# Expert slots counted with scans, and one-hot rounds in another place with another share of engines

**Profile.** One profiled execution on the slowest core, in us unless ns is written; L12 is line 12 of the kernel. 1 busy time (PEld: TensorE's weight loads), 2 busy tenths in 40 slices (PEclk: granted clock), 3 DMA queues, 4 the chain that ended last, 5 costly groups with the idle time before them and its releaser, 6 DMA issues.

```text
span 1620.3 us, 23149 instructions
## 1 busy us (share of the span) xinstructions
PE 1410.9 (87%) x7885; PEld 812.9 (50%) x7886; DVE 1040.8 (64%) x1177; ACT 1151.0 (71%) x852; POOL 280.2 (17%) x249
## 2 busy tenths in 40 slices
PE   6879989898999899944798989999357999999996
PEld 5435545454544455523333434334246777777774
DVE  8665677878888966565356565668873445445443
ACT  5898998999999999727699998997712223222221
POOL 3132001100000100000000000000003555555453
PEclk9989999999999999977899999999779999999998
DMA  8994259999988486636689999883841222222222
GB/s 138 237 240 157 108 189 306 270 296 274 323 280 304 179 224 171 181 106 229 232 303 323 332 309 332 298 289 157 303 184 37 40 39 45 39 43 39 41 39 24
DMA packets 141646, 310.18 MB, mean 191 GB/s; under 512 B 67010, under 2 KB 108970, under 8 KB 125966
## 3 DMA queue, kind: packets, MB, share of 16 engines
q1 hardware_dynamic: 119471, 277.10, 47.7%
q0 software_dynamic: 21552, 31.96, 15.7%
q10 hardware_dynamic: 560, 0.27, 0.1%
HBM read 223.65 MB, written 127.12 MB: 216 GB/s over the span
## 4 chain that ended last, share of the span: by engine, by line
PE 52%; ACT 18%; DMA 13%; DVE 11%; issue 4%; SPq 2%; POOL 1%; DVEq 0%; POOLq 0%; ACTq 0%
PE ps L1331 25%; PE ps L1485 11%; PE ps L1497 9%; ACT ring L693 8%; ACT ring L699 8%; DMA mask<-in_adj_t 4%; DVE ring L928 3%; PE ps L1356 3%; DMA xc<-in_w 2%; DMA stage<-xw_scratch 2%; DMA w_scratch<-xc 1%; PE ps L1416 1%; DVE bnst L1024 1%; DVE hb L1219 1%; DMA e_scratch<-ring 1%
## 5 line engine op out<-in xcount | busy, mean ns | idle before, releaser
L928 DVE TENSOR_TENSOR ring<-ring,mask 128x3328 f32<-128x3328 f32 x156 | 564.2, 3622 | 249.2 <-ACT ring L699 249.1
L1331 PE MATMUL ps<-ring,stage 128*128 128x416 f32 x1664 | 604.7, 527 | 41.9 <-DVE ring L928 27.8
L693 ACT ACTIVATE ring<-f1b,f2h 128x1664 f32<-128x1664 f32 x312 | 506.5, 1669 | 45.6 <-PE ps L1356 22.0
L1331 PEld LDWEIGHTS ps<-ring,stage 128*128 128x128 f32 x1664 | 324.1, 196 | 322.1 <-issue 270.0
L699 ACT ACTIVATE ring<-ring 128x3328 f32<-128x3328 f32 x156 | 462.2, 2963 | 0.1
L1356 PE MATMUL ps<-ring,stage 128*64 128x416 f32 x1664 | 306.5, 523 | 36.3 <-DMA stage<-xw_scratch 27.7
L1497 PE MATMUL ps<-w2p,hp 128*128 x944 | 303.1, 326 | 0.9 <-DVE hp L1227 0.8
L1485 PE MATMUL ps<-xtp,w1p 128*128 128x128 f16 x2832 | 290.8, 221 | 10.1 <-DVE hb L1219 5.4
L1485 PEld LDWEIGHTS ps<-xtp,w1p 128*128 x2832 | 228.7, 98 | 79.0 <-issue 21.3
L1356 PEld LDWEIGHTS ps<-ring,stage 128*64 128x64 f32 x1664 | 121.8, 139 | 220.4 <-issue 181.4
L821 ACT ACTIVATE ysb<-ps,gate_of 128x256 f32<-128x256 f32 x59 | 27.9, 473 | 248.2 <-PE ps L1497 228.3
(11 more groups left out here) (171 smaller groups left out, 756.2 us busy)
## 6 DMA issues: line engine op xcount, KB each, us to landing
e_scratch<-ring SPq DMA_DIRECT2D x52, 1664.0 KB, 7.7
ring<-e_scratch SPq DMA_DIRECT2D x52, 1664.0 KB, 8.0
xc<-in_w SPq DMA_DIRECT2D x64, 256.0 KB, 6.7
w_scratch<-xc SPq DMA_DIRECT2D x64, 256.0 KB, 6.4
mask<-in_adj_t POOLq DMA_DIRECT2D x65, 208.0 KB, 8.6
f1b<-f_scratch SPq DMA_DIRECT2D x7, 1664.0 KB, 10.6
stage<-xw_scratch SPq DMA_DIRECT2D x182, 64.0 KB, 4.3
w1p<-w_scratch SPq DMA_DIRECT2D x8, 1024.0 KB, 8.1
```

The costliest lines, as they stand in the source:

```text
L693: nc.scalar.activation(slot[:, h * HALF:(h + 1) * HALF], f1b[:, gp % 2, h, :], ACT.Tanh, bias=f2h[:, t * H + (gp % 2) * 2 + h:t * H + (gp ...
L928: nc.vector.tensor_tensor(slot.rearrange("p (h n) -> p h n", h=2), slot.rearrange("p (h n) -> p h n", h=2), mask[:, t:t + 1, :].to_broadca ...
L1331: mm = nc.tensor.matmul(ps[:, h * NB + b, 0:BLK], stage[:, s, h * D:h * D + P], first_slot(g)[:, h * HALF + b * BLK:h * HALF + (b + 1) * BLK],
```

**Old kernel.**

| what | us |
|---|---|
| time, median of 3 runs (1618.04 to 1625.72) | 1618.81 |
| the profiled execution's own time | 1622.25 |
| its span in the profile | 1620.3 |
| TensorE busy | 1410.9 (87%) |
| ScalarE busy | 1151.0 (71%) |
| VectorE busy | 1040.8 (64%) |
| GpSimd busy | 280.2 (17%) |
| first two tiles transposed for the experts, start | 1221.05 and 1222.24 |

**Reference program.**

```python
logits = xt @ Wg + bg                       # xt: layernorm of 3327 rows of 256; 8 experts
probs = jax.nn.softmax(logits, axis=-1)
top_p, top_i = jax.lax.top_k(probs, TOP_K)  # TOP_K = 2
top_p = top_p / top_p.sum(axis=-1, keepdims=True)
combine = zeros((T, N_EXPERTS)).at[arange(T)[:, None], top_i].add(top_p)
h = jax.nn.relu(jnp.einsum('td,edf->etf', xt, W1) + b1[:, None, :])
y = jnp.einsum('etf,efd->etd', h, W2) + b2[:, None, :]
out = jnp.einsum('te,etd->td', combine, y)
```

**Change tried.**

- The sums over tiles and over experts are VectorE scans (`tensor_tensor_scan`) in place of ladders of shifted adds. `kept` is 1 but 0 at each expert's first tile, which starts the sum afresh there.
- The gate's exponential comes after the 17th normalised tile, not after the 7th, and VectorE takes its result after the hot matrices have been handed to TensorE.
- A round's product has two values for each slot, row and gate, not three: the flag of a filled slot is folded into the row number, from which NP was subtracted.
- Column one-hots of even rounds are made by VectorE, those of odd rounds by ScalarE (relu(1 - |place - count|)), each kind in one buffer.
- The one-hots lie in the part of `w2p` that later holds expert 2's second weights. These load after `map_ready`; the small load of `b2p` waits for `xn_stored`.
- The rounds come ahead of the packed expert numbers (`eids`) in VectorE's order.

```diff
-            tile_hot = sb("tile_hot", [P, 2, CHUNK, 3, S], F32, later)
-            col_hot = sb("col_hot", [P, 2, CHUNK, P], F32, later)
+        hots = w2p[:, 2 * WG + 1:3 * WG + 1, :].rearrange("p a c -> p (a c)").bitcast(F32)
+        col_hot = hots[:, 0:2 * CHUNK * P].rearrange("p (b c n) -> p b c n", b=2, c=CHUNK)
+        tile_hot = hots[:, 2 * CHUNK * P:2 * CHUNK * (P + 2 * S)].rearrange("p (b c a s) -> p b c a s", b=2, c=CHUNK, a=2)
+        chosen = hots[:, 0:2 * T * E].rearrange("p (k t e) -> p k t e", k=2, t=T)
+        kept = hots[:, 2 * T * E:3 * T * E]
...
             sp.wait_ge(lg_done, 1)
-            for e in (0, 1, 2):
-                load_w2(e)
+            load_w2(0)
+            load_w2(1)
             sp.wait_ge(map_ready, 1)
+            load_w2(2)
+            sp.wait_ge(xn_stored, 32)
             sp.dma_start(b2p[:, :], b2_dram).then_inc(b2_loaded, 16)
...
-                if t == T // 4:
+                if t == 16:
                     act.wait_ge(gate_in, 1)
                     nc.scalar.activation(gate[:, 1, :], gate[:, 0, :], ACT.Exp).then_inc(gate_exp, 1)
+            act.wait_ge(tri_made, 3)
+            act.wait_ge(place_ready, 1)
+            for c in range(1, PAIRS // CHUNK, 2):
+                if c >= 2:
+                    act.wait_ge(hots_used, c - 1)
+                for i in range(CHUNK):
+                    n = c * CHUNK + i
+                    nc.scalar.activation(col_hot[:, 1, i, :], count[:, :], ACT.Abs, scale=-1.0, bias=place[:, 0, n:n + 1]).then_inc(cols_apart, 1)
+                act.wait_ge(cols_apart, CHUNK * (c + 1) // 2)
+                nc.scalar.activation(col_hot[:, 1, :, :], col_hot[:, 1, :, :], ACT.Relu, scale=-1.0, bias=ones[:, 0:1]).then_inc(cols_made, 1)
...
-            cur, d = 0, 1
-            while d < T:
-                nc.vector.tensor_copy(pre[:, 1 - cur, 0:d, :], pre[:, cur, 0:d, :])
-                link(nc.vector.tensor_tensor(pre[:, 1 - cur, d:T, :], pre[:, cur, d:T, :], pre[:, cur, 0:T - d, :], ALU.add))
-                cur, d = 1 - cur, 2 * d
...
+            link(nc.vector.tensor_tensor_scan(ends[:, PAST, :], ones[:, 0:E], ends[:, TILES, :], 0.0, ALU.mult, ALU.add))
...
+            link(nc.vector.tensor_tensor_scan(firsts, kept, steps_in, 0.0, ALU.mult, ALU.add))
...
+            dve.sem_inc(place_ready, 1)
+            nodes = node[:, :, :].rearrange("p k t -> p (k t)")
+            link(nc.vector.tensor_tensor(vals[:, 0, :], nodes, place[:, 0, :], ALU.subtract))
+
+            for c in range(PAIRS // CHUNK):
+                part = slice(c * CHUNK, (c + 1) * CHUNK)
+                if c >= 2:
+                    dve.wait_ge(hots_used, c - 1)
+                if c % 2 == 0:
+                    nc.vector.tensor_tensor(col_hot[:, 0, :, :], spread(place[:, 0, part], P), over(count[:, :], P), ALU.is_equal)
+                if c:
+                    dve.wait_ge(hots_made, c)
+                link(nc.vector.tensor_tensor(in_tile, spread(place[:, 1, part], S), over(count[:, 0:S], S), ALU.is_equal))
+                nc.vector.tensor_tensor(tile_hot[:, c % 2, :, :, :], in_tile.rearrange("p c (a s) -> p c a s", a=1).to_broadcast([P, CHUNK, 2, S]),
+                                        vals[:, :, part].rearrange("p a (c s) -> p c a s", s=1).to_broadcast([P, CHUNK, 2, S]),
+                                        ALU.mult).then_inc(hots_made, 1)
+            dve.wait_ge(hots_used, PAIRS // CHUNK)
+            nc.vector.tensor_scalar(node_of[:, :], ps[:, 0, 0:S], spare[:, 0:1], None, ALU.add)
+            nc.vector.tensor_scalar(gate_of[:, :], ps[:, 0, S:2 * S], 1.0 / Y_SCALE, None, ALU.mult).then_inc(map_ready, 1)
...
-            dve.wait_ge(xn_stored, 32)
-            for c in range(PAIRS // CHUNK):
...
-                nc.vector.tensor_tensor(tile_hot[:, c % 2, :, 1, :], tile_hot[:, c % 2, :, 0, :], spread(nodes[:, part], S), ALU.mult)
-                nc.vector.tensor_tensor(tile_hot[:, c % 2, :, 2, :], tile_hot[:, c % 2, :, 0, :], spread(gates[:, part], S), ALU.mult).then_inc(hots_made, 1)
...
             for c in range(PAIRS // CHUNK):
                 pe.wait_ge(hots_made, c + 1)
+                if c % 2:
+                    pe.wait_ge(cols_made, (c + 1) // 2)
...
-                    last = nc.tensor.matmul(ps[:, 0, 0:3 * S], col_hot[:, c % 2, i, :],
+                    last = nc.tensor.matmul(ps[:, 0, 0:2 * S], col_hot[:, c % 2, i, :],
                                             tile_hot[:, c % 2, i, :, :].rearrange("p a s -> p (a s)"), start=(n == 0), stop=(n == PAIRS - 1))
```

More of the change, by code:

```diff
@@ L156, in build @@
             place = sb("place", [P, 2, 2 * T], F32, later)
-            spare = sb("spare", [P, 2], F32, later)
+            spare = sb("spare", [P, 1], F32, later)
             free = sb("free", [P, S], F32, later)
@@ L164, in build @@
             ones2 = sb("ones2", [2, P], F16, later)
-        with ExitStack() as later:
-            tile_hot = sb("tile_hot", [P, 2, CHUNK, 3, S], F32, later)
-            col_hot = sb("col_hot", [P, 2, CHUNK, P], F32, later)
-            assert 2 * CHUNK * (3 * S + P) <= 2 * NP
         ring = sb("ring", [P, SLOTS, NP])
@@ L247, in build @@
         xn_stored = sem("xn_stored")
+        place_ready = sem("place_ready")
+        cols_apart = sem("cols_apart")
+        cols_made = sem("cols_made")
         hots_made = sem("hots_made")
@@ L322, in build, with spread, over @@
         x_tm = x.rearrange("(t p) f -> p t f", p=P)
+        hots = w2p[:, 2 * WG + 1:3 * WG + 1, :].rearrange("p a c -> p (a c)").bitcast(F32)
[3 more added lines that the diff above has]
+        kept = hots[:, 2 * T * E:3 * T * E]
+        in_tile = hot[:, :, :, :].rearrange("p k t e -> p (k t e)")[:, 0:CHUNK * S].rearrange("p (c s) -> p c s", c=CHUNK)
+        vals = top[:, :, :].rearrange("p t e -> p (t e)")[:, 0:4 * T].rearrange("p (a n) -> p a n", a=2)
+        def spread(a, n):
+            return a.rearrange("p (c a) -> p c a", a=1).to_broadcast([P, CHUNK, n])
+        def over(a, n):
+            return a.rearrange("p (a n) -> p a n", a=1).to_broadcast([P, CHUNK, n])
         consts = [(vecs[:, :, :], vec),
@@ L629, in _ @@
             pool.wait_ge(tri_made, 3)
-            nc.gpsimd.tensor_scalar(spare[:, 0:1], node[:, 0, 0:1], float(NP), None, ALU.add).then_inc(small_free, 1)
-            pool.wait_ge(small_free, 5)
-            nc.gpsimd.tensor_scalar(spare[:, 1:2], spare[:, 0:1], -1.0, None, ALU.mult).then_inc(small_free, 1)
+            nc.gpsimd.tensor_scalar(spare[:, :], node[:, 0, 0:1], float(NP), None, ALU.add).then_inc(small_free, 1)
+            nc.gpsimd.memset(kept, 1.0).then_inc(small_free, 1)
+            pool.wait_ge(small_free, 6)
+            nc.gpsimd.tensor_scalar(node[:, :, :], node[:, :, :], float(-NP), None, ALU.add).then_inc(small_free, 1)
+            nc.gpsimd.memset(kept.rearrange("p (e t) -> p e t", e=E)[:, :, 0:1], 0.0).then_inc(small_free, 1)
             def gather(i):
@@ L1120, in _ @@
             nc.vector.tensor_copy(topf[:, :, :], topi[:, :, 0:2])
[L1121 to L1125, removed]
+            link(nc.vector.tensor_tensor(gate[:, 0, :], top[:, :, 1], top[:, :, 0], ALU.subtract))
+            dve.sem_inc(gate_in, 1)
             dve.wait_ge(tri_made, 3)
@@ L1131, in _ @@
             nc.vector.tensor_tensor(both[:, :, :], hot[:, 0, :, :], hot[:, 1, :, :], ALU.add).then_inc(hot_ready, 1)
+            dve.wait_ge(gate_exp, 1)
+            link(nc.vector.tensor_scalar(vals[:, 1, 0:T], gate[:, 1, :], 1.0, None, ALU.add))
+            link(nc.vector.reciprocal(vals[:, 1, 0:T], vals[:, 1, 0:T]))
+            link(nc.vector.tensor_tensor(vals[:, 1, T:2 * T], vals[:, 1, 0:T], gate[:, 1, :], ALU.mult))
             dve.wait_ge(pos_done, 1)
-            totals = ps[:, 5, 0:T * E].rearrange("p (t e) -> p t e", e=E)
-            ranks = ps[:, 4, 0:T * E].rearrange("p (t e) -> p t e", e=E)
-            link(nc.vector.tensor_copy(pre[:, 0, :, :], totals))
-            cur, d = 0, 1
-            while d < T:
-                nc.vector.tensor_copy(pre[:, 1 - cur, 0:d, :], pre[:, cur, 0:d, :])
-                link(nc.vector.tensor_tensor(pre[:, 1 - cur, d:T, :], pre[:, cur, d:T, :], pre[:, cur, 0:T - d, :], ALU.add))
-                cur, d = 1 - cur, 2 * d
-            TILES, SUM, FIRST = 0, 1, 3
+            totals = ps[:, 5, 0:T * E].rearrange("p (t e) -> p e t", e=E)
+            ranks = ps[:, 4, 0:T * E].rearrange("p (t e) -> p e t", e=E)
+            steps_in = pre[:, 0, :, :].rearrange("p t e -> p (t e)")
+            firsts = pre[:, 1, :, :].rearrange("p t e -> p (t e)")
+            into, first = (a.rearrange("p (e t) -> p e t", e=E) for a in (steps_in, firsts))
+            nc.vector.tensor_copy(into[:, :, 1:T], totals[:, :, 0:T - 1])
+            link(nc.vector.tensor_reduce(ends[:, 5, :], totals, mybir.AxisListType.X, ALU.add))
+            TILES, PAST, FIRST = 0, 1, 2
             full = ps[:, 3, 0:E * T].rearrange("p (e m) -> p e m", e=E)
@@ L1146, in _ @@
```

(20 more changed lines are left out.)

**Estimate beforehand.** A serial chain was taken to set the end: slot counting, row store, one-hots, TensorE sums, then the gather. Sum: 1618.8 - 8.2 - 4.5 - 2.4 + 2 = 1605.7 us, stated as 1606 us, range 1600 to 1612 us.

**Outcome.** The edit saved 0.93% of the run time.

The changed kernel took 1604.83 us (median of 5 runs, 1602.71 to 1607.47) against 1618.41 us for the kernel before (median of 5 runs, 1617.13 to 1625.72): 13.6 us less, ratio 0.9907, 95% interval 0.9885 to 0.9930. The profiled execution took 1604.83 us, its span was 1603.1 us.

A forecast was written before the change was run, and what follows sets the result against it.

The forecast's parts named there:

- all of the stretch, the counting of the slots with it, lay on the chain of waits: Kernel before, up to the map at 1216.97 us: counting, store wait, one-hots and sums set the end one after another.
- The rounds start when the slots are known, 8.2 us gained: Start of the one-hot rounds: about 1182.6 us, not 1190.8 us when the store lands; 8.2 us gained.
- The scans, and no more wait for the gates, 4.5 us gained: Slot counting, 1173.9 to 1182.6 us: scans replace two ladders and VectorE no longer waits for gates first; 4.5 us for both.
- The rounds last 23 us in place of 25.4 us: One-hot rounds: a pair costs 3.3 to 4 us against 3.9 us, so 23 us in place of 25.4 us.
- Expert 2's weights load after the map, 2 us lost: After the map: TensorE waits for all weights before its first tile; load lands in 4.7 us at best; 2 us charged.
- The strongest way to the other side: Rounds at TensorE's low clock, 5 us a pair, weight load 10.3 us: adds about 15 us, near 1621 us; slower 0.02.

**Why the prediction was right.**

The forecast was 1606 us, range 1600 to 1612 us; measured were 1604.83 us. The main cause of the gain is that the one-hot rounds no longer wait for the normalised rows to be stored, because the one-hots were moved out of the buffer that holds those rows. In the profiles the time from the known slots to the first one-hot fell from 8.29 us to 0.39 us, more than half of the 14.0 us by which the routing stretch (from the last step of the row statistics to the first matrix product of the experts) got shorter. With that wait alone put back into the changed kernel VectorE stood idle for 8.88 us and the kernel took 1615.2 us, ratio to the kernel before 0.9966 (0.9942 to 0.9991) against 0.9907 (0.9885 to 0.9930) without it.

The forecast also said that all of the stretch, the counting of the slots with it, lay on the chain of waits of the kernel before. The counting did not. The chain ran through ScalarE's last 19 tiles of normalised rows and their store, and the slots were known 8.29 us before that store let the rounds start:

```profile
1170.07 9.34 ACT ring L795 x19
```

So faster counting moves the end only because the wait is gone; the sum of the forecast allows for that, since it starts the rounds when the slots are known. The store itself was late because ScalarE stood still for 3.84 us in front of the gates' exponential, with those 19 tiles behind it:

```profile
1169.85 0.22 ACT L799 ACTIVATE gate<-gate 128x26 f32<-128x26 f32 x1 [3.84 <-DVE gate L1121]
```

The change puts the exponential behind the 17th tile, and ScalarE no longer waits there. With the wait for the store put back into the changed kernel, the store landed 3.3 us earlier than before, counted from the row statistics. So a part of the wait could have been saved without moving the one-hots; the old kernel with this step alone was not run.

- *The rounds start when the slots are known, 8.2 us gained.* Right, 7.90 us. It has two parts that the forecast put into one. Before, VectorE filled the first 3.5 us of the wait with packing the expert numbers and idled for 4.8 us. Moving the one-hots frees the idle time; the rest is gained because the packing was put behind the map (the finished list of which row and gate each slot has). With the packing alone put back ahead of the rounds the routing stretch was 3.3 us longer (once 0.7 us of a lower TensorE clock elsewhere is taken off) and the kernel took 1609.0 us. Behind the map the packing is hidden: it ended at 1202.3 us, the first tile was transposed at 1204.2 us.
- *The scans, and no more wait for the gates, 4.5 us gained.* A little too much. Counting the slots took 5.76 us in place of 8.70 us, and the hot matrices (which row chose which expert) no longer wait for the gates' exponential, 0.92 us: 3.9 us. Both are read from the traces; no run put the ladders of adds or the early exponential back alone. The scan over 208 elements took 0.59 us, where the addition of two tensors of as many elements took 0.37 us; for 8 elements a scan and a subtraction of two tensors both took 0.17 us, so the scan costs 2.1 ns for each further element ((0.59 - 0.17) / 200) and the plain instruction 1.0 ns. The Trainium skill says in "DVE: opcode table, instruction layouts, handler registers and perf-mode slots", section "Datapath and trigger behaviour", that the built-in `tensor_tensor_scan` runs at half throughput; the trace agrees. The product of the first slots with the hot matrices cost more than its size says as well, 0.98 us for 416 elements.
- *The rounds last 23 us in place of 25.4 us, since ScalarE and TensorE take turns on one buffer at 3.3 to 4 us for a pair of rounds (one with VectorE's columns, one with ScalarE's), against 3.9 us before.* The total is right, 23.12 us, and so are the turns: 3.33 us a pair, 2.04 us for ScalarE, 1.13 us for TensorE and the hand-overs between. The comparison is not. The 3.9 us were a mean over all 13 rounds with their slow start; later two rounds took 3.34 us before the change, too, as TensorE's products for the sixth and the twelfth round of the kernel before show, 10.02 us apart for six rounds:

```profile
1203.04 1.47 PE L1449 MATMUL ps<-tile_hot,col_hot 128*128 128x177 f32 x8 [0.20 <-DVE tile_hot L1201]
...
1213.06 1.47 PE L1449 MATMUL ps<-tile_hot,col_hot 128*128 128x177 f32 x8 [0.20 <-DVE tile_hot L1201]
```

  In the changed kernel the same two starts are 10.00 us apart (1186.36 and 1196.36 us). A pair got no shorter; the 2.3 us lie at the two ends, 1.1 us from the first one-hot to the sixth round's products (11.06 us in place of 12.18 us) and 1.1 us from the twelfth's to the end (2.06 us in place of 3.18 us). At the start TensorE's first two rounds took 3.78 us in place of 5.10 us at the low clock, and at the end the last round's products follow the twelfth's at once. That the total met the forecast is in part luck. Two runs bear out the turns. With a second buffer for ScalarE's columns ScalarE left the chain and the rounds fell to 21.51 us. With VectorE making all columns they lasted 22.88 us, so ScalarE's share as built gains nothing; what VectorE's rounds gain over those before, 2.5 us, comes from the rest: one product of two values in place of two products, and matrix products of 118 columns in place of 177. Which of these two weighs more was not tried.
- *Expert 2's weights load after the map, 2 us lost.* The way was right and the size too large: 1.00 us (7.35 us from the map to the first matrix product of the experts, 6.35 us before; 7.4 to 7.6 us in the four other runs with the late load). The forecast let TensorE wait for the weights. They landed at 1203.7 us, 4.9 us after their issue, but the first gathered rows landed at 1204.1 us, and it was these that the first transpose, at 1204.2 us, waited for. That gather took 4.3 us from issue to landing, with the load under way beside it, where the first gather took 3.0 us before. So the price came through the slower gather, with the weights 0.3 us behind as the next wait. That the load slows the gather is likely but not shown: no run moved the load alone. The packed expert numbers are not the cause, since with them put ahead of the rounds this piece took 7.37 us.
- *The strongest way to the other side, TensorE at the low clock through the rounds:* it did not happen; the low clock lasted only for the first rounds. The busy times by stretch of the changed kernel, with the granted clock behind the engines (1175.3 to 1183 us, the first rounds, and 1183 to 1198.4 us, the others):

```profile
core 0: us, PE busy (x) PEld busy (x) DVE busy (x) ACT busy (x) POOL busy (x), PEclk, DMA share, GB/s
1175.30:1183.00 7.70, 4.96 (x24) 4.51 (x25) 6.30 (x12) 3.76 (x10) 0.00 (x0) 0.63 1.10 393
1183.00:1198.40 15.40, 10.07 (x80) 9.30 (x80) 11.25 (x22) 8.00 (x20) 0.00 (x0) 1.00 0.32 129
```

With a pause of 1.3 us in every pair of rounds TensorE kept the granted clock of 1.00, 2.4 GHz, through the second stretch. In the first stretch it started at half of that and cost 1.89 us a round (16 products in 3.78 us); the kernel before paid the same kind of start, 0.54 over its first 8.6 us of rounds.

The sum came out because the errors are small and nearly cancel: the terms were 8.2, 4.5 and 2.4 us gained and 2 us lost, 13.1 us; the profile has 7.9, 3.9 and 2.3 us, 0.3 us at the writing of the map, and 1.1 us lost (0.06 us of it ahead of the totals), 13.3 us. The remaining 0.7 us of the profile's 14.0 us is the higher clock of seven transposes of the logits (0.91 us in place of 1.62 us), which the profiles of the four variants do not show.

**What to carry to other kernels.**

Ask of every buffer that a critical stage writes who else still holds it: here a store that nobody in the stage needed delayed it by 8 us, and dead or not yet loaded weight space took the stage in at the price of 1 us. Sharing work with an idle engine through a single buffer gains nothing when that engine and the consumer then take turns; compare the sum of the two with what the loaded engine needs alone, and take that from rounds in the steady state, not from a mean that holds the start. Work that nobody needs yet belongs behind the signal that others wait for, once the idle time that used to hide it is gone.

**What was not expected of the hardware.**

- The part of the program ahead of the change, the same in the kernel before, the changed kernel and the four variants, ended between 1156.3 and 1165.8 us. Single spans of this kernel can't be compared below some 10 us; stretches between two marks agreed to a few tenths of a us (the rounds with the same code lasted 23.12, 23.12 and 23.12 us in three kernels).
- VectorE's product that read one operand across its rows, at steps of 26 elements, took 0.98 us for 416 elements, where a product of 472 elements in the rounds took 0.65 us.
- ScalarE's distances and clamps needed no load of a function table in the rounds, though the exponential had needed one of 1.28 us shortly before. The Trainium skill says in "ScalarE: Activation LUTs", section "Table sets: the hidden batching unit", that relu and abs are in every set; the trace agrees: no table load stands between the exponential at 1167.77 us and the end of the rounds.
